# Asking for the first cross attention's loads in its own program, in order of need

**Trace summary.** The page is one execution under the profiler, slowest core; times in us unless marked ns, Lnnn a source line. Parts: engine busy times, 40 slices in busy tenths (PEclk is TensorE's granted clock), DMA queues, the critical chain, the costliest instruction groups (busy, mean ns, idle before and its releaser), DMA issues. The chain is left out here.

```text
span 1684.8 us, 42041 instructions
## 1 busy us (share of the span) xinstructions
PE 1549.8 (92%) x15983; PEld 875.7 (52%) x15983; DVE 1103.2 (65%) x1783; ACT 890.9 (53%) x1207; POOL 693.9 (41%) x541
## 2 busy tenths in 40 slices
PE   7999999999699999999878879999999999995784
PEld 3554554544234434333454436777777777772442
DVE  4656656566599999997437756666666666604546
ACT  5555555554278888888241025555555555531435
POOL 5331000000011111111254019999999999950710
PEclk9999999999699999999999979999999999997897
DMA  7988979877632222221400167556546655212000
GB/s 233 227 233 229 219 217 224 235 207 183 188 99 69 66 65 66 65 67 35 160 2 1 33 159 214 137 153 162 149 122 162 162 139 157 55 36 95 1 1 13
DMA packets 178502, 212.23 MB, mean 126 GB/s; under 512 B 57380, under 2 KB 151856, under 8 KB 173768
## 3 DMA queue, kind: packets, MB, share of 16 engines
q1 hardware_dynamic: 177800, 210.44, 45.7%
q10 hardware_dynamic: 576, 0.00, 0.0%
HBM read 122.78 MB, written 87.57 MB: 125 GB/s over the span
## 5 line engine op out<-in xcount | busy, mean ns | idle before, releaser
L1229 POOL TENSOR_TENSOR x_r<-x_p 128x1024 f16<-128x1024 f32 x256 | 479.0, 1893 | 24.4 <-ACT x_p L1205 17.3
L1244 DVE TENSOR_REDUCE x_mx<-a_all 128x2 f32<-128x1024 f32 x249 | 304.8, 1224 | 147.3 <-PE a_all L1128 147.3
L1205 ACT ACTIVATE x_p<-s_all 128x1024 f32<-128x1024 f32 x256 | 248.4, 1022 | 223.6 <-PE s_all L1111 223.6
L803 ACT ACTIVATE x_p<-s_all 128x1024 f32<-128x1024 f32 x256 | 261.5, 1024 | 60.4 <-PE s_all L710 55.0
L851 DVE TENSOR_REDUCE x_mx<-a_all 128x1 f32<-128x512 f32 x352 | 231.4, 681 | 23.9 <-PE o_all L719 14.9
L1111 PE MATMUL s_all<-x_q,x_k 64*128 64x256 f16 x3072 | 210.2, 270 | 0.0
L1146 PEld LDWEIGHTS o_all<-x_v,x_p 128*128 128x128 bf16 x2048 | 178.8, 97 | 40.1 <-issue 40.1
L1146 PE MATMUL o_all<-x_v,x_p 128*128 128x129 f16 x2048 | 197.3, 221 | 0.9 <-POOL x_r L1229 0.9
L1147 PE MATMUL o_all<-x_v,x_r 128*128 128x65 f16 x2048 | 192.5, 193 | 0.0
L1111 PEld LDWEIGHTS s_all<-x_q,x_k 64*128 64x128 f16 x3072 | 149.5, 94 | 62.2 <-issue 0.8
L1147 PEld LDWEIGHTS o_all<-x_v,x_r 128*128 128x128 f16 x2048 | 180.7, 98 | 0.0
(11 more groups left out here) (382 smaller groups left out, 2761.6 us busy)
## 6 DMA issues: line engine op xcount, KB each, us to landing
values<-vst SPq DMA_DIRECT2D x16, 2064.0 KB, 11.1
x_v<-values SPq DMA_DIRECT2D x32, 1032.0 KB, 5.4
keys<-kst SPq DMA_DIRECT2D x32, 1024.0 KB, 6.9
x_k<-keys SPq DMA_DIRECT2D x128, 256.0 KB, 5.1
wf<-keys SPq DMA_DIRECT2D x192, 64.0 KB, 2.1
values<-vst SPq DMA_DIRECT2D x16, 528.0 KB, 11.8
x_v<-values SPq DMA_DIRECT2D x32, 264.0 KB, 2.6
cf<-in_ctxT SPq DMA_DIRECT2D x16, 512.0 KB, 9.7
```

The costliest lines, as they stand in the source:

```text
L803: act.activation(prob[g % NP][:], chip.s_ps[g % 2][:].rearrange("p (c q) -> p c q", q=SQ), ACT.Exp, scale=hd ** -0.5).then_inc(p_ready, 1)
L1205: act.activation(prob[g % NP][:], chip.s_ps[g % 2][:].rearrange("p (c q) -> p c q", q=SQ), ACT.Exp, scale=hd ** -0.5).then_inc(p_ready, 1)
L1229: pool.tensor_tensor(rest[g % NP][:], prob[g % NP][:], hi, ALU.subtract).then_inc(rest_done, 1)
L1244: dve.tensor_reduce(mx[a[1] % 2][:, n // 4, 2 * (n % 4):2 * (n % 4) + 2], chunk_banks(u, g)[:, :].rearrange("p (h c) -> p h c", h=2), AX.X ...
```

**Old kernel.**

| | us |
|---|---|
| median of three runs (1682.23 to 1684.2) | 1684.02 |
| the profiled execution: its time, its span | 1686.49, 1684.8 |
| granted TensorE clock, mean of the profiled execution | 0.956 |
| busy: TensorE matmul, VectorE, ScalarE, GpSimd | 1549.8, 1103.2, 890.9, 693.9 |
| one reduction of a chunk in the first cross attention (L851, mean) | 0.681 |
| granted clock, 446.2 to 470.0 us | 0.50 |

**Computes.**

```python
def _L0_xattn_ref(src, tgt, attention_mask, Wq, Wk, Wv, Wo):   # H = 16, HD = 16
    q = (tgt @ Wq.T).reshape(b, t, H, HD).transpose(0, 2, 1, 3)
    k = (src @ Wk.T).reshape(b, s, H, HD).transpose(0, 2, 1, 3)
    v = (src @ Wv.T).reshape(b, s, H, HD).transpose(0, 2, 1, 3)
    scores = jnp.einsum('bhtd,bhsd->bhts', q, k) / np.sqrt(HD)
    attn = jax.nn.softmax(jnp.where(mask, scores, -jnp.inf), axis=-1)
    out = jnp.einsum('bhts,bhsd->bhtd', attn, v)
    return out.transpose(0, 2, 1, 3).reshape(b, t, d) @ Wo.T
...
x = x + _L0_xattn_ref(ctx_1024, _layernorm(x, axis=-1), mask_BxS2_bk1, ...)
...
x = x + _L1_xattn_ref(_layernorm(x, axis=-1), ctx_1024, ctx_1024, ...)   # 16 heads of 64
```

**Patch.** In the last chunk of the projection SyncE no longer waits for the small stores, no longer issues the keys of units 2 and 3, and issues the queries of unit 0 alone; the wait for the small stores stands at the end of the block. In the block of the attention the queries of unit 1 come behind the fold matrix, then the values of unit 0, and then for each later unit its keys, its queries and the values of the unit before it.

```diff
@@ project_context, SyncE, step(), inside the loop over l
                         if final and l == 0:
-                            sp.wait_ge(small_stored, 48)
-                            for w in range(2, 4):
-                                cross.load_keys(sp, 0, w)
                             sp.wait_ge(queries.out, 32)
-                            for w in range(2):
-                                cross.load_queries(sp, 0, w)
+                            cross.load_queries(sp, 0, 0)
@@ project_context, SyncE, end of the block
                 step(PAIRS - 1, 1, True, final=True)
                 sp.wait_ge(stage_free[0], PAIRS * OUTS * 16 + 16)
+                sp.wait_ge(small_stored, 48)
                 for w in range(4):
                     sp.wait_ge(cross.rows_in[w], 16 * 6)
@@ cross_attention_small, SyncE
                 sp.dma_start(fold_sb[:], fold).then_inc(fold_in, 16)
+                buffers.load_queries(sp, 0, 1)
                 buffers.load_values(sp, 0, 0)
                 for w in range(2, W):
+                    buffers.load_keys(sp, 0, w)
                     buffers.load_queries(sp, 0, w)
-                for w in range(1, W):
-                    buffers.load_values(sp, 0, w)
+                    buffers.load_values(sp, 0, w - 1)
+                buffers.load_values(sp, 0, W - 1)
```

**Effect.** New time over old: 0.9955, so close to no change.

The changed kernel took 1675.85 us (median of five runs, 1672.56 to 1677.95) against 1683.71 us (five runs, 1682.23 to 1684.20) beside it: ratio 0.9955, 95% interval 0.9941 to 0.997, or 7.6 us less by that ratio (5 to 10). The profiled execution took 1677.95 us, with a span of 1676.2 (before 1684.8).

The account below looks back on a forecast made before the run. It took the kernel to be bound, where the change acts, by the sync queue's hand-over at the projection block's end: 1684.0 - 7.9 (earlier start) + 0.7 (query wait), about 1676.8 us, range 1672.8 to 1680.5.

Parts of the forecast that it names:

- What bounds the stretch: End of the projection's block: the sync queue, issuing key and query loads before the last value store, holds all engines.
- The start, 7.9 us sooner: At the block's end: value store issued at about 436.3 instead of 444.19, so the attention starts about 7.9 us sooner.
- The wait for the second unit's queries, taken as 0.7 us: Early attention: queries issued until about 447.1, landing one or two us later; TensorE wants them at 448 to 450; 0.7 us.
- The sum: Whole kernel: 1684.0 less 7.9 for the earlier start plus 0.7 for the query wait, about 1676.8 us.
- The strongest way to slower, loads stuck behind the wide stores: Attention's start: reordered loads stuck behind 4 MB of stores, second and third units each waiting about 7 us; near 1690; slower 0.03.
- The clock: Around the gap: a 3.5 us gap may still lower it; staying up would return about 1.4 us, little of it counted.

**Why the prediction was right, and where its terms were off.**

The main cause of the outcome: ahead of the last value store of the projection, SyncE's queue no longer waits for the small stores and no longer issues twelve key loads, so that the block ends, and with it the attention begins, 8.8 us sooner after VectorE's last instruction of the projection. With the key loads and that wait moved and the second unit's queries left in place, the kernel was 0.52% and 0.53% faster in two sessions, the change 0.45% and 0.48%, all four intervals overlapping. With the key loads and the wait left in place and only the second unit's queries moved, there was no gain (+0.12%, -0.02 to +0.25). With the wait alone put back into the change, 0.30% of gain was left.

- *What bounds the stretch.* The prediction held that neither TensorE nor VectorE ends the projection's block, but the queue that issues its loads and stores. That was right. With the value store issued as early as in the change, but the eighteen loads issued behind it in the same block, TensorE stood still for 18.89 us and the kernel was 4.6 us slower than before: the block ends with the last issue, whatever it is. After the change the queue is no longer late: the last value store leaves 0.09 us after VectorE, before 7.97 us.

The Trainium skill, "DMA: Bandwidth & Descriptors", section "Issuing engines are not separate DMA queues", calls the sequencer's time to start a DMA "usually small relative to the DMA itself". For a single load the trace before agrees: 0.45 us to issue, against 2.2 us (keys) and 1.7 us (queries) in the median until it has landed. For the sum it does not hold, as the landings overlap and the issues do not: the 24 loads took 10.94 us of the queue (5.43 + 5.51), and the measurement decides.

- *The start, 7.9 us sooner.* The step was right and a little small. From VectorE's last remainder (its last instruction of the projection) to the first product of the attention it was 9.94 us before and 1.17 us after, 8.8 us less. The value store left 7.9 us sooner, as forecast; the other 0.9 us is its own issue, which took 0.37 us instead of 1.32. It now stands 4.1 us behind the wide key stores (430.56 to 434.65) instead of right behind them; that this is why was not tried alone.

- *The wait for the second unit's queries, taken as 0.7 us.* The term was mis-sized: TensorE waited 1.70 us, and 3.17 us when the change was run again. The issue as a whole came out near the forecast, by two misses that nearly cancel: the fold matrix took 3.38 us instead of 5.59, the six queries behind it 5.16 us instead of 3.3, as the 2 MB value store was still on its way. So the queue was through with them 8.55 us after the attention's start (435.73 to 444.28), where the forecast had 8.9. Off were the two ends of the wait. The first product with these queries came 2.5 us after their last issue, where the forecast gave the landing 1 to 2 us. And TensorE wanted them 9.39 us after the start, where the forecast had 9.8 to 11.8: it went by the 11.58 us to the first unit's maxima, but the product that needs the second unit's queries comes ahead of these, 9.6 us after the start in the trace before.

- *The sum.* The wait costs less than its length, since VectorE's reductions pace the unit (VectorE was busy for 22.13 of the 23.80 us from 446.2 to 470.0 before the change) and VectorE stood idle for 1.19 of the 1.70 us. The first unit's maxima came 12.65 us after the attention's start instead of 11.58, so the wait took back 1.1 us. 8.8 - 1.1 is 7.7 us, as measured (7.6). The forecast had 7.9 - 0.7, so 7.2 us: both terms were too small, with opposite signs, and part of the closeness of the sum is luck.

The Trainium skill, "DMA: Bandwidth & Descriptors", section "Queues, rings and completion order", says that SP's DMAs share one ring on each of the 16 engines, taken in ring order. The traces agree: the 16 KB fold matrix, issued right behind the store, landed 9.8 us later after the change and 12.6 us before it, 0.3 to 0.4 us after the store itself in both, where 8 KB of queries issued ahead of the wide stores before the change took 1.7 us in the median.

- *The strongest way to slower, loads stuck behind the wide stores.* The mechanism is real, but its size was a quarter to two thirds of the 7 us feared for a unit (1.7 to 4.5 us in the runs), and it struck the second unit alone. TensorE waited for no keys or queries of the third and fourth units.

- *The clock.* The prediction counted on little, and there was little: the granted clock fell to 0.50 behind the shorter gap too (0.83 on average from 434.8 to 438.2, then 0.50) and came back with the earlier start (0.75 from 458 to 464), where before the change it was still 0.50 up to 470. From the second unit's maxima to the third's it took 11.50 us after the change and 11.91 before, 0.4 us less.

**What to carry to other kernels.**

Where all engines wait at the end of a block, look at what the issuing queue does last: loads for the next block that stand before the last store, or behind it in the same block, can delay every engine by their issue time, even when their data are small, and so can a wait ahead of them. Move them to where the next block has work to cover them, but leave those that it needs first in the old place if the queue is free there: here the move of the second unit's queries was worth nothing, since its 2.3 us of gap came back as a wait of 3.2 us. Ask for a load's landing behind a large store by the trace, not by its size.

**What the runs showed of the hardware.**

The issue of a small load is no constant: six query loads took 2.73 us with the queue free and 5.16 us in the wake of a 2 MB store, and twelve key loads 5.43 us against 13.33 directly behind one. And TensorE's clock went to 1.2 GHz (0.50) behind a gap of 2.52 us as it did behind the gap of 11.30 us, though TensorE had taken up its products again at 435.73, before the fall (0.77 on average from 436 to 438, then 0.50).

How long the third unit took goes with when the clock came back. In the two runs of the kernel with the key loads moved alone, the second unit's maxima were done at 461.25 and at 460.98 us. In the first the clock rose between 464 and 466 us (0.70 on average there), and the third unit's maxima came 11.91 us after the second's; in the other it rose between 460 and 462 us (0.68), and they came after 10.61 us. The other six traces lie in the same order: 10.61 us in the three where the clock was back before the second unit's maxima, 11.50, 11.52 and 11.91 us in the three where it came later. So two runs of one kernel differ by 1.3 us here, which the gap and the wait do not show.
